# Who copies the masked queries of the fourth head: VectorE or ScalarE

## The chip, the cores and the metric

The kernel runs on one core of a Trainium2 chip. The metric is the device time of one execution in microseconds (us), as the median of several runs. One further execution was recorded by the hardware profiler; all rows below come from it.

## The reference, cut to what matters

One layer of an RWKV-6 network on an input of 4 sequences x 2048 tokens x 512 channels, followed by a feed-forward layer with ternary weights, each with a residual and a layer norm. The part that the change touches is the recurrence over tokens, with 16 heads of 32 channels:

```python
def step(S, inp):
    r_t, k_t, v_t, d_t = inp
    kv = k_t[..., :, None] * v_t[..., None, :]
    y = jnp.einsum('bhk,bhkj->bhj', r_t, S + u[None, :, :, None] * kv)
    S = d_t[..., None] * S + kv
    return (S, y)
```

Within a chunk of 64 tokens this is a triangular matrix of products of a query r_t and an earlier key k_s, weighted by the product of all decays d between s and t. Around it stand the token mixing (two small matrix products and a tanh), the projections r, k, v, g, the decay, a group norm, the gate and the output projection. The feed-forward part is x @ W_fc, gelu, layer norm, @ W_proj.

## The kernel before, in words

The 2048 tokens are cut into 32 tiles of 64 tokens, each for all 4 sequences (256 columns). Tiles run one after the other; all engines run the same loop over tiles, each with its own instruction list in a fixed order, and meet only through semaphores. In tile `it` the attention of this tile is interleaved by hand with the feed-forward part of tile `it - 1` (the calls `ffn.up`, `ffn.down`, `ffn.stats` and so on), so that TensorE has matmuls to run while the attention waits for other engines.

The triangular matrix of a chunk is built in levels. The first level (n = 1, matmuls `l1_0` and `l1_1`, L498) covers the diagonal and the nearest neighbours; then the levels n = 2, 4, 8, 16 (L515) and n = 32 (L537) each add the blocks between a left and a right half of 2n tokens. Before a level is multiplied, the queries in RM (right halves) are scaled in place by one more factor of decay and the keys in KM (left halves) likewise:

- `scale_right(i, n)` on VectorE (L1284, 128x512) scales the right halves of RM and counts up `r_scaled`. It has to wait until the copies of the level before have been taken from RM, so it waits for `rb_act` and `rb_dve`.
- `scale_left(i, n)` on VectorE (L1295, 128x512) scales the left halves of KM and counts up `k_scaled`.
- The scaled queries of a level are then copied into RB, where the four heads of a row group stand side by side with zeros between them (the "masked queries"). One copy moves one head: 32 partitions x 512 elements. In the kernel before, ScalarE copies heads 0, 1 and 2 (through the helper at L758) and VectorE copies head 3 (`queries`, L1274). Both wait for `r_scaled`, and for the matmuls that last read that half of RB (`w_full`).
- TensorE multiplies the level (L515) once `k_scaled`, `rb_act` and `rb_dve` allow it, with one part of the feed-forward's `ffn.down` (L698) behind each level.
- VectorE moves the result under a mask into A (`copy_predicated`, L1346) after `scale_right` of the next level but one, `scale_left` of the next and `queries`.

Behind the levels ScalarE copies the diagonal blocks and the l32 block into AB (`matrices`, L758), and TensorE runs l32 (L537), the state's part (`from_state`, L558), the turned keys (L546) and the chunk's part (`from_chunk`, L574).

The semaphore `rb_dve` counts 7 per tile before: 2 for the first level's even tokens (L1312, which multiply by u and stay on VectorE) and 5 for `queries`. `rb_act` counts 7 per tile as well: 2 for the odd tokens of the first level, 5 for the copies of the levels.

Also on ScalarE's list between the copies: `gate(0)` ahead of them, `ffn.up(0, 3)` (a gelu L937, four scalings L946, a square L948) behind the copies of i = 0, and `gate(1)` (L854) behind those of i = 1. On VectorE's list: the mask of the first level (L1326), `ffn.up` (four L1479 and an addition L1471) twice.

Of the kernel before, what the change touches and what calls it, by code (L numbers as in the profile page):

```python
# [22 lines left out]
HPG = 128 // HD  # L23
# [25 lines left out]
W_SEQ = [("l1_0", "dve"), ("l1_1", "dve"), ("l2", "dve"), ("l4", "dve"), ("l8", "dve"), ("l16", "dve"),  # L49
         ("l32", "act"), ("xt0", "dve"), ("xt1", "dve")]  # L50
# [58 lines left out]
def rwkv_ffn_kernel(nc, x_ch, x_tok, w_all, w1, w2a, w2b, td1, td2, par, wfc, wpj, ffn_wb, c_f32, c_mask, out,  # L109
                    tiles=TILES):  # L110
    with ExitStack() as ctx:
# [3 lines left out]
        def sem(name):  # L115
            return ctx.enter_context(nc.semaphore(name))
# [101 lines left out]
        w_full, w_act, w_dve = sem("w_full"), sem("w_read_act"), sem("w_read_dve")  # L218
# [10 lines left out]
        rb_act, rb_dve = sem("rb_act"), sem("rb_dve")  # L229
        r_scaled, k_scaled, tot_ready = sem("r_scaled"), sem("k_scaled"), sem("tot_ready")  # L230
# [14 lines left out]
        W = Ring(W_SEQ, 2, w_full, {"act": w_act, "dve": w_dve}, banks=W_BANKS)  # L245
# [8 lines left out]
        def cc(buf, c):  # L254

            return buf[:, c * COLS:(c + 1) * COLS]

        def halves(buf, n):

            v = buf.rearrange("p (q two n) -> p q two n", two=2, n=n)  # L260
            return v[:, :, 0, :], v[:, :, 1, :]

        def grow(v, n):

            return v.unsqueeze(2).broadcast_to([v.shape[0], v.shape[1], n])

        def rows(h):
            return slice(HD * h, HD * (h + 1))

        def level_queries(i, n, h):  # L270

            return (RB[i % 2][rows(h), :, h, :].rearrange("p c (q n) -> p c q n", n=n),
                    halves(RM[rows(h), :], n)[1].rearrange("p (c q) n -> p c q n", c=KC))

        NPL = len(LEVELS) + 2
# [78 lines left out]
        def _(pe):  # L354
# [11 lines left out]
            def against_second(v, n):  # L366

                pe.wait_ge(second_quantised, n + 1)
                part = SECOND_ORDER[n]
                for m in range(MH // 4 * part, MH // 4 * (part + 1)):  # L370
                    for h in (VHI, VLO):
                        mm = pe.matmul(psF[:, v, :], h[:, v, m:m + 1].broadcast_to([128, 128]), WPJ[:, m, :],
                                       start=(n == 0 and m == 0 and h is VHI), stop=(n == 3 and m == MH // 4 * part + 3 and h is VLO))
                if n == 3:
                    mm.then_inc(su_pe, 1)
# [43 lines left out]
            def tile(it, first, ffn):  # L419
# [70 lines left out]
                for p in range(PAIRS):  # L490
                    name = f"l1_{p}"
                    W.wait_free(pe, it, name, first)
                    pe.wait_ge(rb_dve, 7 * it + p + 1)
                    pe.wait_ge(rb_act, 7 * it + p + 1)
                    for c in range(KC):
                        for q in range(4):
                            o = 128 * p + BLK * q
                            mm = pe.matmul(psW[BLK * q:BLK * (q + 1), W.bank(name), 128 * c:128 * (c + 1)],  # L498
                                           cc(K1, c)[:, o:o + BLK], RB[p][:, c, :, BLK * q:BLK * (q + 1)],
                                           start=True, stop=True, skip_group_check=True)  # L500
                    mm.then_inc(w_full, 1)
# [4 lines left out]
                for i, n in enumerate(LEVELS):  # L506
                    name = f"l{n}"
                    W.wait_free(pe, it, name, first)
                    pe.wait_ge(k_scaled, NPL * it + i + 1)
                    pe.wait_ge(rb_act, 7 * it + i + 3)  # L510
                    pe.wait_ge(rb_dve, 7 * it + i + 3)
                    for c in range(KC):
                        for q in range(8):
                            o = 256 * (q // 4) + 64 * c
                            mm = pe.matmul(psW[BLK * (q % 4):BLK * (q % 4 + 1), W.bank(name), o:o + 64],  # L515
                                           cc(KM, c)[:, BLK * q:BLK * (q + 1)],
                                           RB[RB_SEQ[name]][:, c, :, 16 * q:16 * (q + 1)],
                                           start=True, stop=True, skip_group_check=True)
                    mm.then_inc(w_full, 1)
                    if ffn:  # L520
                        ffn.down(0, i)
                    if first and i < 2:
                        against_second(i, 0)

                pe.wait_ge(k_scaled, NPL * it + 5)
                pe.wait_ge(rb_act, 7 * it + 7)
                pe.wait_ge(rb_dve, 7 * it + 7)
                pe.wait_ge(r_scaled, NPL * it + 6)
                pe.wait_ge(p_act, P.read(it, "v1"))
                if not first:  # L530
# [225 lines left out]
        def _(act):  # L756
            def copy(o, i):
                return act.activation(o, i, ACT.Copy)  # L758
# [39 lines left out]
            def tile(it, first, ffn):  # L798
# [20 lines left out]
                for g in range(2):  # L819
                    act.wait_ge(p_full, P.full(it, f"k{g}"))  # L820
                    src = psP[:, P.bank(f"k{g}"), :]
# [30 lines left out]
                def gate(g):  # L852
                    act.wait_ge(p_full, P.full(it, f"g{g}"))
                    act.activation(G[:, 512 * g:512 * (g + 1)], psP[:, P.bank(f"g{g}"), :], ACT.Tanh, scale=0.5).then_inc(gate_tanh, 1)  # L854
# [4 lines left out]
                for i, n in enumerate(LEVELS + (BLK,)):  # L859
                    act.wait_ge(r_scaled, NPL * it + i + 1)  # L860
                    act.wait_ge(w_full, W.full(it, W_SEQ[i][0]))
                    for h in range(HPG - 1):
                        dst, src = level_queries(i, n, h)
                        e = copy(dst, src)
                    e.then_inc(rb_act, 1)
                    if i == 0 and ffn:
                        ffn.up(0, 3)
                    if i == 1:
                        gate(1)
# [49 lines left out]
            def feed_forward(j, before):  # L919
# [35 lines left out]
                return FeedForward(tokens=tokens, up=up, alone=alone)  # L955

            over_tiles(act, tile, feed_forward)

        @block.gpsimd
# [134 lines left out]
        def _(dve):  # L1094
            def after_wait(i):

                dve.memset(PAUSE[:, i:i + 1], 0.0)
# [128 lines left out]
            def tile(it, first, ffn):  # L1226
# [39 lines left out]

                if ffn:
                    ffn.up(0, 1)
                def queries(i, n):

                    dve.wait_ge(r_scaled, NPL * it + i + 1)
                    dve.wait_ge(w_full, W.full(it, W_SEQ[i][0]))
                    dst, src = level_queries(i, n, HPG - 1)
                    dve.tensor_copy(dst, src).then_inc(rb_dve, 1)  # L1274

                def scale_right(i, n):

                    tl = TOT[n].rearrange("p (q two) -> p two q", two=2)[:, 0, :]
                    right = halves(RM, n)[1]
                    dve.wait_ge(rb_act, 7 * it + i + 2)  # L1280
                    dve.wait_ge(rb_dve, 7 * it + i + 2)
                    if i:
                        dve.wait_ge(r_scaled, NPL * it + i)
                    dve.tensor_tensor(right, right, grow(tl, n), ALU.mult).then_inc(r_scaled, 1)  # L1284

                def scale_left(i, n):

                    tr = TOT[n].rearrange("p (q two) -> p two q", two=2)[:, 1, :]
                    if i == 0:
                        dve.wait_ge(k1_odd, it + 1)  # L1290
                    else:
                        dve.wait_ge(w_full, W.full(it, f"l{n}"))
                        dve.wait_ge(k_scaled, NPL * it + i)
                    left = halves(KM, n)[0]
                    dve.tensor_tensor(left, left, grow(tr, n), ALU.mult).then_inc(k_scaled, 1)  # L1295
# [20 lines left out]
                dve.wait_ge(tot_ready, NPL * it + 6)  # L1316
                scale_right(0, 1)
                scale_left(0, 1)
                queries(0, 2)
                if not first:  # L1320
                    dve.wait_ge(p_dve, P.read(it - 1, "rb1"))
                    dve.wait_ge(ab_diag, 2 * it)
# [7 lines left out]
                if ffn:  # L1330
                    ffn.up(0, 2)
                scale_right(1, 2)
                queries(1, 4)
                if ffn:
                    ffn.up(0, 3)
                for i, n in enumerate(LEVELS):
                    scale_right(i + 2, 2 * n)
                    scale_left(i + 1, n)
                    if i + 2 < NPL - 1:
                        queries(i + 2, 4 * n)  # L1340
                    av = A.rearrange("p (h q two n) -> p h q two n", two=2, n=n, h=2 * HEADS)[:, :, :, 1, :]
                    nq = 16 // n
                    data = psW[:, W.bank(f"l{n}"), :].rearrange("p (h q n) -> p h q n", h=2 * HEADS, n=n)
                    mask = CM[:, 16 * i:16 * (i + 1)].rearrange("p (q n) -> p q n", n=n).unsqueeze(1).broadcast_to([128, 2 * HEADS, nq, n])
                    after_wait(i)
                    dve.copy_predicated(av, mask, data).then_inc(w_dve, 1)  # L1346
                    dve.wait_ge(w_dve, W.read(it, f"l{n}"))
# [286 lines left out]
```

## Time and profile before

| | |
|---|---|
| time, median of 3 runs | 3046.74 us (3043.46 to 3048.01) |
| time of the profiled execution | 3045.84 us |
| span of the profiled execution, first to last instruction | 3044.0 us |
| mean granted TensorE clock | 0.99 |
| busy: TensorE, VectorE, ScalarE, GpSimd | 95%, 81%, 64%, 31% |

In the views, PE is TensorE, PEld its weight loads, DVE VectorE, ACT ScalarE, POOL GpSimd; L12 is line 12 of the kernel. Times in a timeline are us from the start of the span. The idle time in brackets is that of the engine just before the row, with the instruction that ended it. The busy share of TensorE counts overlapping matmuls and does not say that TensorE is at its peak.

### The profile page before, as it was taken

The numbers are of one execution on the slowest core, as the hardware profiler recorded it, in microseconds if no ns is written. First come the engines' busy times: TensorE is split into PE (matmuls) and PEld (weight loads), VectorE is DVE, ScalarE is ACT, GpSimd is POOL, SyncE is SP. The second block draws the span as 40 slices with busy tenths as digits, with TensorE's granted clock in tenths as the row PEclk, the third lists the DMA queues.
The fourth block names the chain that finished last, engine by engine and source line by source line (L and its number), as shares of the span: only waits on it lengthen the run. The fifth ranks groups of instructions, "written<-read, shape, count | busy, mean of one in ns | idle before, by whom it ended". The sixth has DMA issues, their size and how long they took to land.

```text
span 3044.0 us, 101639 instructions
## 1 busy us (share of the span) xinstructions
PE 2891.1 (95%) x40249; PEld 2119.7 (70%) x40249; DVE 2477.5 (81%) x5433; ACT 1937.0 (64%) x4095; POOL 936.3 (31%) x790
## 2 busy tenths in 40 slices
PE   4799999999999999999999999999999999999997
PEld 3476767777767777767777767777767777767775
DVE  6778888878888878788878788778888778888787
ACT  2466667766667666666666667666667666667664
POOL 4223333233333233333233332233332233332232
PEclk8899999999999999999999999999999999999999
DMA  5000000000000000000000000000000000000000
GB/s 217 16 16 16 23 16 20 19 23 16 23 16 20 19 23 16 23 12 23 19 23 16 23 12 23 19 23 16 23 13 23 19 23 16 23 13 20 23 23 15
DMA packets 22522, 73.40 MB, mean 24 GB/s; under 512 B 2804, under 2 KB 3060, under 8 KB 20468
## 3 DMA queue, kind: packets, MB, share of 16 engines
q1 hardware_dynamic: 22132, 67.10, 6.3%
q8 instruction: 379, 6.21, 0.8%
q14 instruction: 11, 0.09, 0.0%
HBM read 50.31 MB, written 16.78 MB: 22 GB/s over the span
## 4 chain that ended last, share of the span: by engine, by line
PE 62%; DVE 24%; issue 10%; ACT 3%; DVEq 1%; DMA 0%; SPq 0%; ACTq 0%; POOL 0%; POOLq 0%
PE psP L432 18%; PE psF L685 12%; PE psP L474 7%; PE psP L660 6%; PE psF L698 4%; DVE HIDDEN L1479 4%; DVE ARENA L1205 3%; PE psY L574 2%; PE psY L558 2%; DVE ARENA L1346 2%; DVE SUMS L1471 2%; DVE ARENA L1284 2%; PE psW L515 1%; DVE ARENA L1414 1%; DVE ARENA L1193 1%
## 5 line engine op out<-in xcount | busy, mean ns | idle before, releaser
L432 PE MATMUL psP<-ARENA,WALL 128*128 128x256 f32 x3072 | 697.0, 382 | 2.0 <-ACT ARENA L810 1.4
L758 ACT ACTIVATE ARENA<-ARENA 32x512 f32<-32x512 f32 (+3 forms) x930 | 524.4, 564 | 191.9 <-DVE ARENA L1284 95.3
L432 PEld LDWEIGHTS psP<-ARENA,WALL 128*128 128x128 f32 x3072 | 576.7, 191 | 79.5 <-POOL ARENA L996 2.6
L1479 DVE SCALAR_TENSOR_TENSOR HIDDEN<-GG,FWB,HIDDEN 128x128 f16<-128x128 f32 x1024 | 346.9, 399 | 283.4 <-ACT HIDDEN L946 278.2
L685 PE MATMUL psF<-XHI,WFC 128*128 128x128 f16 x4032 | 481.3, 220 | 1.7 <-DVE ST L1499 1.7
L698 PE MATMUL psF<-WPJ,HIDDEN 128*128 128x512 f16 x2016 | 472.7, 380 | 9.6 <-ACT GG L937 9.6
L685 PE MATMUL psF<-XLO,WFC 128*128 128x128 f16 x4032 | 479.7, 220 | 0.0
L982 POOL TENSOR_TENSOR MT<-ARENA 32x256 fp32r<-32x256 f32 x330 | 321.6, 975 | 446.2 <-ACT ARENA L758 417.5
L996 POOL TENSOR_TENSOR ARENA<-ARENA,XT 128x1024 f32<-128x1024 f32 x128 | 281.6, 2200 | 511.4 <-DVE ARENA L1205 511.4
L685 PEld LDWEIGHTS psF<-XHI,WFC 128*128 128x128 f16 x4032 | 392.0, 98 | 40.1 <-issue 32.5
L685 PEld LDWEIGHTS psF<-XLO,WFC 128*128 128x128 f16 x4032 | 396.0, 98 | 17.6 <-issue 10.3
L989 POOL TENSOR_TENSOR FV<-FV,CF 128x1 f32<-128x1 f32 x64 | 68.1, 1064 | 1004.2 <-DVE FV L1505 1004.2
L946 ACT ACTIVATE HIDDEN<-GG,FWB 128x128 f16<-128x128 f32 x1024 | 327.4, 390 | 25.5
L698 PEld LDWEIGHTS psF<-WPJ,HIDDEN 128*128 128x128 f16 x2016 | 182.2, 98 | 215.2 <-issue 13.9
L937 ACT ACTIVATE GG<-psF 128x512 f32<-128x512 f32 x252 | 149.9, 595 | 240.5 <-PE psP L432 135.9
L660 PE MATMUL psP<-WALL,ARENA 128*128 128x512 f32 x512 | 233.4, 598 | 1.9
L474 PE MATMUL psP<-WALL,ARENA 128*128 128x512 f32 x512 | 224.9, 592 | 0.0
L758 ACT ACTIVATE ARENA<-psP 128x256 f32<-128x256 f32 (+1 forms) x192 | 93.8, 528 | 179.7 <-PE psP L432 179.7
L937 ACT ACT_TABLE_LOAD x62 | 79.5, 1283 | 158.0 <-PE psP L474 153.0
L474 PEld LDWEIGHTS psP<-WALL,ARENA 128*128 128x128 f32 x512 | 94.9, 190 | 107.2 <-issue 107.2
L660 PEld LDWEIGHTS psP<-WALL,ARENA 128*128 128x128 f32 x512 | 92.3, 189 | 109.2 <-issue 91.9
L1205 DVE SCALAR_TENSOR_TENSOR ARENA<-psX,PAR,XX 128x256 f32<-128x256 f32 x324 | 140.9, 476 | 33.6 <-PE psX L410 33.6
(193 smaller groups left out, 5028.3 us busy)
## 6 DMA issues: line engine op xcount, KB each, us to landing
XT<-x_ch SPq DMA_DIRECT2D x33, 520.0 KB, 3.4
ARENA<-x_tok SPq DMA_DIRECT2D x32, 512.0 KB, 4.9
out<-OUTX SPq DMA_DIRECT2D x64, 256.0 KB, 2.0
WALL<-w_all SPq DMA_DIRECT2D x5, 1024.0 KB, 16.9
ARENA<-wfc SPq DMA_DIRECT2D x3, 1024.0 KB, 9.2
OUTX<-w2a SPq DMA_DIRECT2D x4, 256.0 KB
WPJ<-wfc SPq DMA_DIRECT2D x1, 1024.0 KB, 13.0
WPJ<-wpj SPq DMA_DIRECT2D x1, 1024.0 KB, 18.9
```

What stands on the lines that cost most here:

```text
L432: mm = pe.matmul(psP[:, P.bank(f"{name}{g}"), COLS * c:COLS * (c + 1)], WALL[:, w, k, 128 * (2 * g + c):128 * (2 * g + c + 1)], cc(XF[slot ...
L474: mm = pe.matmul(psP[:, P.bank(f"v{p}"), :], cc(XF[1], k)[:, 128 * p:128 * (p + 1)], WALL[:, W_V, k, :], start=(k == 0), stop=(k == KC - 1))
L660: mm = pe.matmul(psP[:, P.bank(f"wo{p}"), :], cc(YSB, k)[:, 128 * p:128 * (p + 1)], WALL[:, W_O, k, :], start=(k == 0), stop=(k == KC - 1))
L685: mm = pe.matmul(bank[:, 128 * m:128 * (m + 1)], WFC[:, k, 128 * (4 * g + m):128 * (4 * g + m + 1)], x[:, p, k, :], start=(k == 0 and part ...
L698: mm = pe.matmul(bank, h[:, m, :], WPJ[:, m, :], start=(m == 0 and h is HHI), stop=(m == MH - 1 and h is HLO))
L758: return act.activation(o, i, ACT.Copy)
L937: act.activation(GG[:, u % 2, 0, :], bank, ACT.Gelu).then_inc(f_act, 1)
L946: e = act.activation(HHI[:, k, :], GG[:, u % 2, 0, 128 * m:128 * (m + 1)], ACT.Copy, scale=FWB[:, 0, k:k + 1])
L982: pool.tensor_tensor(MT[f][rows(1 + 2 * (n % 2)), :], whole, high, ALU.subtract).then_inc(mt_low, 1)
L996: pool.tensor_tensor(v, v, xcur, ALU.add).then_inc(xf_ready, 1)
L1205: e = dve.scalar_tensor_tensor(out=cc(XF[(f + 1) % 2], k), in0=M_BANKS[M.bank(f"{name}{g}")][:, COLS * c:COLS * (c + 1)], scalar=PAR[:, k, ...
L1479: e = dve.scalar_tensor_tensor(out=HLO[:, k, :], in0=GG[:, u % 2, 0, 128 * m:128 * (m + 1)], scalar=FWB[:, 0, k:k + 1], in1=HHI[:, k, :], ...
```

## The change

ScalarE copies all four heads of a level's masked queries; VectorE's `queries` and its five calls per tile go. `rb_dve` now counts 2 per tile, and the waits for it in the levels go or are rewritten.

```diff
@@ tensor
-                    pe.wait_ge(rb_dve, 7 * it + p + 1)
+                    pe.wait_ge(rb_dve, 2 * it + p + 1)
...
                     pe.wait_ge(rb_act, 7 * it + i + 3)
-                    pe.wait_ge(rb_dve, 7 * it + i + 3)
...
                 pe.wait_ge(rb_act, 7 * it + 7)
-                pe.wait_ge(rb_dve, 7 * it + 7)
@@ scalar
                     act.wait_ge(r_scaled, NPL * it + i + 1)
                     act.wait_ge(w_full, W.full(it, W_SEQ[i][0]))
-                    for h in range(HPG - 1):
+                    for h in range(HPG):
                         dst, src = level_queries(i, n, h)
                         e = copy(dst, src)
                     e.then_inc(rb_act, 1)
@@ vector
-                def queries(i, n):
-
-                    dve.wait_ge(r_scaled, NPL * it + i + 1)
-                    dve.wait_ge(w_full, W.full(it, W_SEQ[i][0]))
-                    dst, src = level_queries(i, n, HPG - 1)
-                    dve.tensor_copy(dst, src).then_inc(rb_dve, 1)
-
                 def scale_right(i, n):
...
                     dve.wait_ge(rb_act, 7 * it + i + 2)
-                    dve.wait_ge(rb_dve, 7 * it + i + 2)
+                    dve.wait_ge(rb_dve, 2 * it + 2)
...
                 scale_left(0, 1)
-                queries(0, 2)
...
                 scale_right(1, 2)
-                queries(1, 4)
...
                     scale_left(i + 1, n)
-                    if i + 2 < NPL - 1:
-                        queries(i + 2, 4 * n)
```

## Rows read from the trace of the kernel before

**Rows 1.** The page: busy time of each engine, with its share of the span.

```profile
PE 2891.1 (95%) x40249; PEld 2119.7 (70%) x40249; DVE 2477.5 (81%) x5433; ACT 1937.0 (64%) x4095; POOL 936.3 (31%) x790
```

**Rows 2.** The chain that ended last: start, us, work.

```profile
1569.48 1.22 DVE SUMS L1471
...
1575.33 0.42 DVE ARENA L1274
...
1661.15 1.22 DVE SUMS L1471
```

**Rows 3.** Groups of instructions by line and shape, ScalarE and VectorE, whole span.

```profile
L758 ACT ACTIVATE ARENA<-ARENA 32x512 f32<-32x512 f32 x608 | 385.7, 634 | 183.6 <-DVE ARENA L1284 95.3 <-DVE ARENA L1346 66.0 <-PE psY L574 17.7
...
L1274 DVE COPY ARENA<-ARENA 32x512 f32<-32x512 f32 x160 | 67.8, 424 | 12.3 <-PE psW L498 8.1
```

**Rows 4.** Who waited for whom: us in total, times, longest.

```profile
DVE ARENA L1284 <- ACT ARENA L758: 14.8, 61, 1.5
...
DVE ARENA L1284 <- DVE ARENA L1346: 6.6, 30, 0.2
```

**Rows 5.** Timeline of ScalarE, levels of one middle tile: start, us, instructions.

```profile
1659.01 2.04 ACT L758 ACTIVATE ARENA<-ARENA 32x512 f32<-32x512 f32 x3
1661.08 0.60 ACT L937 ACTIVATE GG<-psF 128x512 f32<-128x512 f32 x1
...
1663.51 1.90 ACT L758 ACTIVATE ARENA<-ARENA 32x512 f32<-32x512 f32 x3
1665.43 0.60 ACT L854 ACTIVATE ARENA<-psP 128x512 f32<-128x512 f32 x1
...
1669.88 1.91 ACT L758 ACTIVATE ARENA<-ARENA 32x512 f32<-32x512 f32 x3 [1.59 <-DVE ARENA L1284]
1672.71 1.91 ACT L758 ACTIVATE ARENA<-ARENA 32x512 f32<-32x512 f32 x3 [0.92 <-DVE ARENA L1284]
1676.67 1.27 ACT L758 ACTIVATE ARENA<-ARENA 32x512 f32<-32x512 f32 x2 [2.05 <-DVE ARENA L1346]
1677.97 1.19 ACT L758 ACTIVATE ARENA<-psW 32x512 f32<-32x512 f32 x2
```

**Rows 6.** Timeline of VectorE in the same levels.

```profile
1665.66 0.68 DVE L1284 TENSOR_TENSOR ARENA<-ARENA,TOT 128x512 f32<-128x512 f32 x1
...
1669.08 0.69 DVE L1284 TENSOR_TENSOR ARENA<-ARENA,TOT 128x512 f32<-128x512 f32 x1 [0.22 <-DVE ARENA L1346]
...
1670.40 0.42 DVE L1274 COPY ARENA<-ARENA 32x512 f32<-32x512 f32 x1
1670.88 0.06 DVE L1097 MEMSET PAUSE<- 1x1 f32 x1
...
1671.90 0.69 DVE L1284 TENSOR_TENSOR ARENA<-ARENA,TOT 128x512 f32<-128x512 f32 x1 [0.22 <-ACT ARENA L758]
...
1674.72 0.69 DVE L1284 TENSOR_TENSOR ARENA<-ARENA,TOT 128x512 f32<-128x512 f32 x1 [0.22 <-ACT ARENA L758]
1675.34 0.68 DVE L1295 TENSOR_TENSOR ARENA<-ARENA,TOT 128x512 f32<-128x512 f32 x1
```

**Rows 7.** Timeline of TensorE, end of the same levels.

```profile
1670.61 1.10 PE L515 MATMUL psW<-ARENA 128*32 128x64 f32 x64 [0.44 <-DVE ARENA L1295]
...
1674.51 1.90 PE L698 MATMUL psF<-WPJ,HIDDEN 128*128 128x512 f16 x8
1676.55 1.08 PE L537 MATMUL psW<-ARENA 128*32 128x128 f32 x32
...
1679.30 1.08 PE L574 MATMUL psY<-ARENA,V 128*32 128x128 f32 x32
```

**Rows 8.** Windows: stretch, length, busy us of each engine, granted clock, DMA share, GB/s.

```profile
98.00:101.00 3.00, 1.57 (x67) 0.97 (x64) 2.78 (x6) 2.16 (x4) 0.00 (x0) 1.00 0.03 5
101.00:104.00 3.00, 1.21 (x68) 1.07 (x72) 2.77 (x8) 1.43 (x3) 0.00 (x0) 0.84 0.00 0
104.00:115.00 11.00, 9.08 (x233) 7.25 (x233) 6.89 (x11) 6.81 (x12) 1.97 (x2) 0.73 0.17 51
...
1664.40:1676.50 12.10, 11.57 (x289) 6.56 (x288) 11.15 (x21) 7.25 (x12) 0.00 (x0) 1.00 0.01 3
```

## The prediction, made before the changed kernel was run

> **What bounds the kernel now.** I read the page first: TensorE is busy for 95% of the span, VectorE for 81%, ScalarE for 64% [rows 1]. Read as averages these three numbers favour the change, since work goes from a full engine to an emptier one. They cover a whole tile, though, and the change sits in one stage of it. So the second view is the chain that ended last. It repeats every tile: the addition L1471 comes at 1569.48 and again at 1661.15, a pitch of 91.67 us, and in the level stage the chain runs through VectorE, with the copy L1274 on it [rows 2]. The third view is the list of waits: scale_right (L1284) waits for a ScalarE copy 61 times, 14.8 us in all, so about 0.24 us twice a tile, and for VectorE's own masked move 30 times [rows 4]. The fourth view, the timelines of one middle tile, says why.
>
> Take the round from one scale_right to the next. VectorE starts L1284 at 1669.08 and ends it at 1669.77. ScalarE starts its three copies at 1669.88, 0.11 us later, and ends them at 1671.79. VectorE starts the next L1284 at 1671.90, again 0.11 us later, and says that it had waited 0.22 us for ScalarE [rows 5, 6]. So the round is 0.69 + 0.11 + 1.91 + 0.11 = 2.82 us, closed on itself: the queries can only be scaled again when they have been copied, and copied when they have been scaled. The next round, 1671.90 to 1674.72, is 2.82 us too [rows 6]. In these two rounds ScalarE, the engine that is idle for 0.92 us and 1.59 us ahead of its copies [rows 5], sets the pace. Its idle time is time in which it waits for VectorE in the same loop, not time to spare. In the round before, 1665.66 to 1669.08, VectorE's own list sets it: that L1284 ended its wait on L1346 [rows 6].
>
> **The change part by part.** *Removed:* five VectorE copies per tile of 424 ns, 160 in all, 67.8 us [rows 3]. At a level the step from the copy to the next instruction is 1670.40 to 1670.88, 0.48 us [rows 6]. In the two rounds that ScalarE closes this frees time in which VectorE then waits longer, and is worth nothing there. In the round that VectorE closes it is worth up to 0.48 us.
>
> *Added:* a fourth ScalarE copy in each of five groups. Its price is the same shape at 634 ns [rows 3]; three in a row take 1.91 us [rows 5], 0.64 us each, so they do not overlap in the trace, and a group of four takes 2.55 us.
>
> The Trainium skill, page "ScalarE: Activation LUTs", section "What ACT_TABLE_LOAD costs", says that back-to-back ACTIVATEs overlap by about 93 ns. An estimate by that page: the fourth copy would cost 0.54 us instead of 0.64. The rows above differ from it for these 32-partition copies, and I go by the rows; the rival below prices the other reading.
>
> *The sum, walked through one tile.*
>
> Step 1, copies of i = 0 and i = 1. ScalarE is back to back from 1659.01 (the gelu follows at 1661.08, directly behind the copies' end at 1661.05) to the end of the copies of i = 1 at 1663.51 + 1.90 = 1665.41 [rows 5]. Two added copies move this end to about 1666.68, and scale_right(2) can start 0.11 us later, at 1666.79. It started at 1665.66 [rows 6]: +1.13 us. The cover was only 1665.66 - 1665.41 - 0.11 = 0.14 us. VectorE's own list ahead of it got 0.84 us shorter (two copies), but it no longer ends last.
>
> Step 2, the first round. Gate(1) takes 0.60 us behind the copies [rows 5] and is done at about 1667.3, ahead of the end of scale_right(2) at 1667.48, so it stays hidden. The new round is 0.69 + 0.11 + 2.55 + 0.11 = 3.46 us, so scale_right(3) starts at 1670.25 against 1669.08: +1.17. Here VectorE set the old round of 3.42 us, and the two prices cancel almost exactly: a longer ScalarE side takes over from a shortened VectorE side (3.42 - 0.48 = 2.94 us, now with 0.5 us of wait).
>
> Steps 3 and 4, the two rounds that ScalarE already closed: each grows from 2.82 to 3.46, +0.64. scale_right(4) is at 1673.71 (+1.81), scale_right(5) at 1677.17 (+2.45).
>
> Step 5, what is late next. Behind scale_right(5) stand scale_left(4) and the masked move of l16; ScalarE's two diagonal copies wait for that move (1676.67), then come two copies of the l32 block, 1677.97 + 1.19 = 1679.16, and TensorE's from_chunk (L574) started at 1679.30, 0.14 us behind [rows 5, 7]. So the delay of 2.45 us reaches TensorE's in-order list at L574 whole. On the way, l32 itself (L537) waited for the end of the down projection at 1674.51 + 1.90 = 1676.41; scale_left(4) ended at 1676.02 [rows 6, 7], so about 0.4 us of cover is there for l32, and TensorE now waits ahead of each level, as it does once already for 0.44 us [rows 7]. That cover does not help, since L574 is tied to ScalarE. What is queued behind L574 is everything else of the tile on TensorE; VectorE's outputs wait for L574, GpSimd's block copy and state decay too, and the next tile's first matmuls stand behind them on each list. No transfer is issued differently. I find no work behind the levels that is not itself behind L574 or l32, so nothing gives the delay back before the next tile's levels.
>
> Sum: 2.45 us x 32 tiles = 78 us (the first tile has no feed-forward part in it; I take it like the rest). Against the profiled execution: 3045.84 + 78 = 3124 us; that execution lies 0.9 us under the median of the runs, which changes nothing here.
>
> *Bounds of the sum.* Two places are less sure than the rounds: the 0.14 us of cover in step 1 and the cancelling in step 2. From below, if only the two rounds that ScalarE closes grow, 2 x 0.64 = 1.27 us per tile, 41 us. From above, if every one of five copies shows in full, 5 x 0.64 = 3.18 us, 102 us. The walk is nearer to the upper middle, because ScalarE is seen back to back in step 1.
>
> **The rivals.**
>
> *Early levels hide their copies* (3087 us). Speaks for it: VectorE also runs two blocks of feed-forward work there, and they get 0.84 us earlier. Against: those blocks wait for ScalarE's scalings, which move behind the added copy, and the cover is 0.14 us.
>
> *All five copies show* (3148 us). It would need step 2's round to gain nothing from VectorE's shorter list. The list is shorter by 0.48 us in that round, so this wants another wait that I do not see.
>
> *The copies overlap* (3109 us): the fourth costs 0.54 us. Then step 1 is 2 x 0.54 - 0.14 = 0.94, step 2 brings it to 0.89, steps 3 and 4 add 1.08: 1.97 us per tile, 63 us. Against it: three copies at 634 ns take 1.91 us, no less. The page named above is what speaks for it.
>
> *Faster* (about 3000 us). One mechanism: the VectorE copy leaves the chain at three levels a tile (the chain shows it at 1575.33 [rows 2]), and ScalarE's fourth copy is hidden. Then a round is 0.45 us shorter, three rounds, 1.4 us per tile, 45 us. It decides at the point where ScalarE's group of four fits in the shorter VectorE round: 2.82 - 0.48 = 2.34 us, less 0.69 and 0.22 for scale_right and the two hand-overs, 1.43 us, so 0.36 us per copy. The trace has 0.64.
>
> *TensorE's clock falls in the stage* (about 3230 us). Now 11.57 us of matmuls stand in 12.10 us at a granted clock of 1.00; with 2.45 us more the share is 0.80. In the first tile the clock held 1.00 at 1.57 us of 3, then fell to 0.84 and, in the 11 us behind, 0.73 [rows 8], which is a mixture of the levels 2.4 and 1.2 GHz. If each tile lost as much as those 14 us did, 0.25 x 14 = 3.5 us more, it would be 107 us on top. Against: the share had dropped to about a half for 6 us there, and here each round of 3.46 us still holds some 2.9 us of matmuls.
>
> **How the numbers follow.** The walk as it stands: 0.70, its own range 3112 to 3136 (0.15 us of cover or hand-over per tile is 5 us, and three such places can add). Copies overlapping: 0.07. All five showing: 0.07. Early levels hidden: 0.08. Clock: 0.04. Faster: 0.03. That some wait not seen in the rows makes it come out even: 0.01. The range 3104 to 3150 takes in the first three, 0.84. Slower by over 0.2% (6 us, about what a measurement of this kernel can tell from no change): 0.70 + 0.07 + 0.07 + 0.08 + 0.04 = 0.96; within it 0.01; faster 0.03.
>
> **What the profile after would show.** Right: groups of four copies of 2.55 us on ScalarE; scale_right waiting for ScalarE three to four times a tile instead of two, in total some 75 to 100 us instead of 14.8; rounds of 3.46 us between the last three scale_rights; TensorE idle ahead of the levels; a pitch of 94.1 us per tile; the copy L1274 gone from VectorE and its busy time 68 us less, ScalarE's 101 us more; the rest of the tile unchanged in length. Wrong: copies shorter than 0.6 us in a group, an l32 that starts less than 2 us later against the start of the levels, a stage behind L574 that shrinks, or a granted clock under 1.00 in the stage.

## The result, and the profile after

The changed kernel takes 3111.64 us (median of 4 runs, 3108.69 to 3112.46) against 3047.34 us for the kernel before (median of 4 runs here): ratio 1.0214, 95% interval 1.0201 to 1.0227, or 64.3 us slower. The forecast was 3124 us and 78 us, in the range 3104 to 3150. Sign and place were right; the size was too large by a fifth, and, as the experiments show, some of the reasons given for it were wrong.

The page and the views of the changed kernel that answer to [rows 1], [rows 3], [rows 4] and the last of [rows 8]; scale_right is now L1275, ScalarE's copy L756:

```profile
PE 2893.9 (93%) x40249; PEld 2118.2 (68%) x40249; DVE 2412.9 (78%) x5273; ACT 2039.0 (66%) x4255; POOL 937.1 (30%) x790
```

```profile
L756 ACT ACTIVATE ARENA<-ARENA 32x512 f32<-32x512 f32 x768 | 487.3, 635 | 153.5 <-DVE ARENA L1333 63.7 <-DVE ARENA L1275 57.5 <-PE psY L572 21.5
```

```profile
DVE ARENA L1275 <- ACT ARENA L756: 132.6, 122, 2.6
```

```profile
1700.10:1714.30 14.20, 11.77 (x289) 6.58 (x289) 9.88 (x20) 10.48 (x17) 0.00 (x0) 1.00 0.01 2
```

160 more copies at 635 ns are 102 us of ScalarE; VectorE is busy 65 us less. scale_right waits for ScalarE 122 times instead of 61, 132.6 us instead of 14.8. The level stage grew by about 2 us, at a granted clock of 1.00 as before. Its timelines, one middle tile, ScalarE, then VectorE (scale_right, and scale_left(4), L1286, in the last row), then TensorE:

```profile
1694.80 2.71 ACT L756 ACTIVATE ARENA<-ARENA 32x512 f32<-32x512 f32 x4
...
1698.25 1.28 ACT L944 ACTIVATE HIDDEN<-GG,FWB 128x128 f16<-128x128 f32 x4
...
1699.96 2.53 ACT L756 ACTIVATE ARENA<-ARENA 32x512 f32<-32x512 f32 x4
1702.52 0.60 ACT L852 ACTIVATE ARENA<-psP 128x512 f32<-128x512 f32 x1
1703.25 2.55 ACT L756 ACTIVATE ARENA<-ARENA 32x512 f32<-32x512 f32 x4
1706.63 2.54 ACT L756 ACTIVATE ARENA<-ARENA 32x512 f32<-32x512 f32 x4 [0.84 <-DVE ARENA L1275]
1710.01 2.54 ACT L756 ACTIVATE ARENA<-ARENA 32x512 f32<-32x512 f32 x4 [0.83 <-DVE ARENA L1275]
```

```profile
1702.52 0.69 DVE L1275 TENSOR_TENSOR ARENA<-ARENA,TOT 128x512 f32<-128x512 f32 x1 [0.68 <-ACT ARENA L756]
...
1705.83 0.69 DVE L1275 TENSOR_TENSOR ARENA<-ARENA,TOT 128x512 f32<-128x512 f32 x1 [0.75 <-ACT ARENA L756]
...
1709.21 0.69 DVE L1275 TENSOR_TENSOR ARENA<-ARENA,TOT 128x512 f32<-128x512 f32 x1 [1.44 <-ACT ARENA L756]
...
1712.59 0.69 DVE L1275 TENSOR_TENSOR ARENA<-ARENA,TOT 128x512 f32<-128x512 f32 x1 [1.45 <-ACT ARENA L756]
1713.20 0.68 DVE L1286 TENSOR_TENSOR ARENA<-ARENA,TOT 128x512 f32<-128x512 f32 x1
```

```profile
1703.95 1.10 PE L514 MATMUL psW<-ARENA 128*32 128x64 f32 x64 [0.88 <-DVE ARENA L1286]
...
1714.30 1.08 PE L535 MATMUL psW<-ARENA 128*32 128x128 f32 x32 [0.74 <-DVE ARENA L1286]
...
1717.17 1.08 PE L572 MATMUL psY<-ARENA,V 128*32 128x128 f32 x32 [0.17 <-ACT ARENA L756]
```

The groups of four take 2.54 us as forecast, so copies do not overlap. But the round is 1712.59 - 1709.21 = 3.38 us, not 3.46: ScalarE ends at 1706.63 + 2.54 = 1709.17, and VectorE starts 0.04 us later, not the 0.11 us that the prediction had read out of [rows 5, 6].

To see all tiles at once, the starts of four instructions were taken from the timelines of each run and averaged over 28 tiles, the fourth to the 31st (us): from the first gate, `gate(0)`, to scale_right(2), the three rounds between scale_rights, from scale_right(5) to VectorE's first `outputs`, and the pitch of a tile. The rest of the tile, 69.5 us, stayed within 0.1 us in every run. Differences in the text are taken before rounding and can lie 0.01 us off the table.

| run | gate to (2) | (2) to (3) | (3) to (4) | (4) to (5) | (5) to outputs | pitch |
|---|---|---|---|---|---|---|
| before | 7.13 | 3.42 | 2.83 | 2.82 | 5.87 | 91.60 |
| after | 8.21 | 3.31 | 3.38 | 3.38 | 5.72 | 93.55 |
| e1, two heads on ScalarE late | 7.13 | 3.42 | 2.82 | 2.82 | 5.86 | 91.57 |
| e2, no VectorE copy | 6.89 | 2.77 | 2.74 | 2.75 | 6.18 | 90.84 |
| e3, early groups | 8.21 | 3.48 | 2.90 | 2.90 | 5.84 | 92.92 |
| e4, late groups | 7.12 | 3.30 | 3.38 | 3.38 | 5.88 | 92.60 |
| e5, early groups, same waits | 8.21 | 3.42 | 2.83 | 2.82 | 5.92 | 92.74 |
| e6, all groups, same waits | 8.21 | 3.31 | 3.38 | 3.38 | 5.84 | 93.70 |
| e7, own wait moved | 7.13 | 2.99 | 2.77 | 2.75 | 5.85 | 91.02 |
| e8, GpSimd, all groups | 7.46 | 2.76 | 2.74 | 2.74 | 5.98 | 91.25 |
| e9, after, own wait moved | 8.21 | 3.30 | 3.38 | 3.38 | 5.72 | 93.55 |
| e10, GpSimd late, own wait moved | 7.12 | 2.66 | 2.75 | 2.74 | 6.07 | 90.91 |
| e11, after, same partitions | 7.35 | 2.95 | 3.03 | 3.03 | 5.73 | 91.71 |

After against before: +1.08, -0.11, +0.56, +0.56, -0.14, in all +1.95 us per tile; times 32 that is 62 of the 64.3 us. (The span grew by 66.5 us; the profiled execution of before reached the first gate at 84.94 us, those of all others at 86.4 to 87.4, so nearly 2 us of that lie in the set-up of one execution.)

### The profile page after: what moved, and what is told of

Read it like the earlier page. It is cut to its first block, busy times and chain, and to the rows that moved or that the text cites. A ratio compares the mean times of both kernels' runs of the same rounds, so it can differ in the third digit from the quotient of the medians.

```text
span 3110.5 us, 101260 instructions
## 1 busy us (share of the span) xinstructions
PE 2893.9 (93%) x40249; PEld 2118.2 (68%) x40249; DVE 2412.9 (78%) x5273; ACT 2039.0 (66%) x4255; POOL 937.1 (30%) x790
## 4 chain that ended last, share of the span: by engine, by line
PE 49%; ACT 20%; DVE 17%; issue 12%; DMA 0%; ACTq 0%; DVEq 0%; SPq 0%; POOL 0%; POOLq 0%
ACT ARENA L756 14%; PE psP L432 13%; PE psF L683 10%; PE psP L474 7%; PE psP L658 6%; ACT HIDDEN L944 3%; DVE ARENA L1203 3%; DVE ARENA L1275 2%; DVE HIDDEN L1466 2%; PE psY L572 2%; PE psF L696 2%; ACT GG L935 2%; DVE ARENA L1191 1%; DVE ARENA L1401 1%; DVE SUMS L1455 1%
## 5 line engine op out<-in xcount | busy, mean ns | idle before, releaser
L756 ACT ACTIVATE ARENA<-ARENA 32x512 f32<-32x512 f32 (+2 forms) x1090 | 626.4, 575 | 161.7 <-DVE ARENA L1333 63.7
L1466 DVE SCALAR_TENSOR_TENSOR HIDDEN<-GG,FWB,HIDDEN 128x128 f16<-128x128 f32 x1024 | 358.0, 411 | 315.2 <-ACT HIDDEN L944 311.1
L944 ACT ACTIVATE HIDDEN<-GG,FWB 128x128 f16<-128x128 f32 x1024 | 327.2, 390 | 25.5
L1275 DVE TENSOR_TENSOR ARENA<-ARENA,TOT 128x512 f32<-128x512 f32 x160 | 110.7, 692 | 141.0 <-ACT ARENA L756 132.6
L756 ACT ACTIVATE ARENA<-psP 128x256 f32<-128x256 f32 (+1 forms) x192 | 93.8, 528 | 178.0 <-PE psP L432 178.0
L514 PEld LDWEIGHTS psW<-ARENA 128*32 128x32 f32 x8192 | 120.8, 110 | 111.3 <-issue 111.3
L514 PE MATMUL psW<-ARENA 128*32 128x64 f32 x8192 | 140.9, 220 | 54.3 <-DVE ARENA L1286 52.8
```

Of the source, the lines that this page charges most:

```text
L944: e = act.activation(HHI[:, k, :], GG[:, u % 2, 0, 128 * m:128 * (m + 1)], ACT.Copy, scale=FWB[:, 0, k:k + 1])
L1466: e = dve.scalar_tensor_tensor(out=HLO[:, k, :], in0=GG[:, u % 2, 0, 128 * m:128 * (m + 1)], scalar=FWB[:, 0, k:k + 1], in1=HHI[:, k, :], ...
```

## The experiments

Two readings of the late rounds were set against each other. The prediction (theory B below) let ScalarE close them. The rows after suggested theory A: VectorE's own list closed them, with a wait that the trace had put down to ScalarE. This is the row ahead of the wait in the kernel before, VectorE's timeline:

```profile
1670.95 0.73 DVE L1346 COPY_PREDICATED ARENA<-CM,psW 128x512 f32<-128x512 uint32 x1
```

The masked move ends at 1671.68. VectorE then waits for its own semaphore (`dve.wait_ge(w_dve, ...)`), and scale_right starts at 1671.90, 0.22 us later. In the round before, where [rows 6] name L1346 as the releaser, the gap is 0.22 us too. ScalarE's copies had ended at 1671.79.

**e1, two heads on ScalarE in the last two groups.**

```diff
-                    for h in range(HPG - 1):
+                    for h in range(HPG - 1 if i < 3 else HPG - 2):
```

> The kernel before, but ScalarE copies only two heads instead of three in the last two groups (i = 3 and 4), VectorE still head 3; head 2 of these two groups is left out. Theory A (VectorE closes the last two rounds, by its own list and its 0.22 us wait for its own masked move; ScalarE's copies end about 0.08 us earlier than needed): rounds from scale_right(3) to (5) stay at 2.82 us, the time stays at 3047 us within 4. Theory B (as predicted: ScalarE closes these rounds): without ScalarE's 0.64 us they fall to what VectorE's list takes without a wait, 2.60 us, 0.44 us per tile, 3033 us.

Measured: 3045.37 us, ratio 0.9997 (0.9988 to 1.0007). ScalarE's groups are down to 1.27 us and the rounds are where they were. ScalarE, VectorE and the list of waits of this run (scale_right is L1292, the masked move L1354):

```profile
1669.96 1.27 ACT L764 ACTIVATE ARENA<-ARENA 32x512 f32<-32x512 f32 x2 [1.59 <-DVE ARENA L1292]
```

```profile
1671.03 0.73 DVE L1354 COPY_PREDICATED ARENA<-CM,psW 128x512 f32<-128x512 uint32 x1
1671.98 0.69 DVE L1292 TENSOR_TENSOR ARENA<-ARENA,TOT 128x512 f32<-128x512 f32 x1 [0.22 <-DVE ARENA L1354]
```

```profile
DVE ARENA L1292 <- DVE ARENA L1354: 19.9, 90, 0.2
```

The same 0.22 us ahead of scale_right, now 90 times and all put down to the masked move. Theory B falls.

**e2, VectorE's copies left out.** `queries` returns at once, and `rb_dve` counts 2 per tile; nobody copies head 3.

> The kernel before without VectorE's five copies, ScalarE still three heads; head 3 is left out. It prices the removed half of the change alone. Theory A: the last two rounds fall from 2.82 to 0.69 + 0.11 + 1.91 + 0.03 = 2.75 us, where ScalarE closes them; the round from scale_right(2) to (3) falls from 3.42 to about 2.8. Theory B: they stay at 2.82 and the earlier round falls to 2.94. In both TensorE (1.03 + 1.83 us per level) is then the next limit, so the time falls by about 0.6 us per tile to some 3025 us.

Measured: 3022.26 us, ratio 0.9922 (0.9905 to 0.9939). The last two rounds are 2.74 and 2.75, so ScalarE's three copies close a round 0.08 us below VectorE's 2.82. VectorE's copies had cost 24 us where they were; that much of a faster kernel was real, but not with a fourth copy on ScalarE.

**e3, the change in the groups i = 0 and 1 only.**

```diff
-                    for h in range(HPG - 1):
+                    for h in range(HPG if i < 2 else HPG - 1):
...
+                    if i not in DQ:
+                        return
...
-                    dve.wait_ge(rb_dve, 7 * it + i + 2)
+                    dve.wait_ge(rb_dve, rb_of(it, i - 1))
```

The two lines on `DQ` stand in `queries`, with `DQ = (2, 3, 4)`. `rb_dve` counts 5 per tile, and `rb_of` gives the value to wait for; TensorE's waits for `rb_dve` are renumbered in the same way.

> The change only in the groups i = 0 and 1: ScalarE copies four heads there, three in the later groups, where VectorE keeps head 3. Theory A: scale_right(2) comes 1.09 us later, the rounds behind keep 3.42, 2.82, 2.82; up to 0.14 us is given back at the outputs: 0.95 to 1.09 us per tile, 3078 to 3082 us. Theory B (the predicted walk): 1.13 us per tile, 3083 us. Where early levels hide their copies it would stay at 3047.

Measured: 3086.85 us, ratio 1.0134 (1.0117 to 1.0151). The first step is +1.08 as after the whole change. But the rounds behind it, in which nothing was moved, are longer by 0.06, 0.08 and 0.08 us, which neither theory had. VectorE's idle time in them went from 0.22 to 0.29 us (L1354 is the masked move):

```profile
1690.65 0.69 DVE L1292 TENSOR_TENSOR ARENA<-ARENA,TOT 128x512 f32<-128x512 f32 x1 [0.28 <-DVE ARENA L1354]
...
1693.55 0.69 DVE L1292 TENSOR_TENSOR ARENA<-ARENA,TOT 128x512 f32<-128x512 f32 x1 [0.29 <-ACT ARENA L764]
```

**e4, the change in the groups i = 2, 3 and 4 only.** As e3 with the groups exchanged: `DQ = (0, 1)`, and ScalarE copies three heads where i < 2, four behind.

> The change only in the groups i = 2, 3 and 4: ScalarE copies four heads there, three in the first two, where VectorE keeps head 3. Theory A: the round from scale_right(2) to (3) goes from 3.42 to 3.30 us, the next two from 2.82 to 3.38, 0.14 us is given back at the outputs: 0.87 us per tile, 3075 us. Theory B (the predicted walk): +0.04, +0.64, +0.64 us, 1.32 us per tile, 3089 us.

Measured: 3080.32 us, ratio 1.0114 (1.0097 to 1.0131). Rounds of 3.30, 3.38 and 3.38 as theory A had them; the 0.14 us at the outputs is not given back, which is why it is 5 us slower than theory A's number.

**e5, the early groups with the waits of before.** The copies are those of e3. What differs from e3 is how the semaphore counts, and with it the values that are waited for:

```diff
-                    e.then_inc(rb_dve, 1)
+                    e.then_inc(rb_dve, 3 if p else 1)
```

> The early half of the change again (ScalarE four heads in groups i = 0 and 1), but VectorE's first-level semaphore is raised by three at once instead of counting anew, so that every wait keeps the value, and the text, that it has in the kernel before. Theory A (the extra 0.06 to 0.08 us per round that the early half showed is the arithmetic of the new wait value on VectorE's list): rounds back at 3.42, 2.82, 2.82, the whole 1.09 us later per tile, 3081 us. Rival: it is the memory traffic or the later start that stretches these rounds; then they stay at 3.48 and 2.90 and the time at 3087.

Measured: 3083.66 us, ratio 1.0120 (1.0103 to 1.0137); rounds back at 3.42, 2.83, 2.82. So the stretched rounds of e3 come from the new counting, 0.22 us per tile. That it is the computing of one more value on VectorE's list is the likely reason, but only argued: in the kernel before, `rb_act` and `rb_dve` are waited for at the same value, 7 * it + i + 2, and in e3 at two. A value of its own is not enough: in e2 the wait for `rb_dve` has one too, 2 * it + 2 in every round, and where VectorE's own wait closes a round there, the gap is 0.22 us again (1655.89 to 1656.11):

```profile
1654.57 1.32 DVE L1354 COPY_PREDICATED ARENA<-CM,psW 128x512 f32<-128x512 uint32 x1
...
1656.11 0.69 DVE L1292 TENSOR_TENSOR ARENA<-ARENA,TOT 128x512 f32<-128x512 f32 x1 [0.22 <-ACT ARENA L764]
```

The time is 3 us above theory A's number; 5.92 us to the outputs, against 5.87, accounts for about half of that.

**e6, the whole change with the waits of before.** `range(HPG)`, no `queries`, the first level raises `rb_dve` by six at once, all old waits stay.

> The whole change, but with all of TensorE's and VectorE's waits for the VectorE semaphore kept as in the kernel before (the first level raises it by six at once), so that only the copies move. Theory A (the 0.14 us that the changed kernel gives back behind the levels comes from the waits that TensorE's list lost): from scale_right(5) to the outputs it takes 5.87 us again instead of 5.72, the time is 3112 + 0.14 x 32 = 3116 us. Rival (it comes from the shorter VectorE list or from TensorE's cover): 5.72 us and 3112.

Measured: 3115.74 us, ratio 1.0222 (1.0205 to 1.0239), against 1.0214 for the change; the intervals overlap, so the rows have to decide. The tile is 0.14 us longer, 0.11 us of it on the way to the outputs. VectorE's scale_left(4) and TensorE's l32 in e6:

```profile
1715.51 0.68 DVE L1295 TENSOR_TENSOR ARENA<-ARENA,TOT 128x512 f32<-128x512 f32 x1
```

```profile
1716.72 1.08 PE L537 MATMUL psW<-ARENA 128*32 128x128 f32 x32 [0.74 <-DVE ARENA L1295]
```

l32 starts 0.53 us behind the end of scale_left(4) (1716.19), in the changed kernel 0.42 us (1713.88 to 1714.30); TensorE had been idle for 0.74 us in both, and only the wait for `rb_dve` ahead of l32 is one more in e6. So most of what the changed kernel gives back behind the levels is the waits that TensorE's list lost, not the moved copy.

**e7, VectorE's own wait moved, on the kernel before.**

```diff
+                    if i:
+                        dve.wait_ge(w_dve, W.read(it, f"l{LEVELS[i - 1]}"))
                     after_wait(i)
                     dve.copy_predicated(av, mask, data).then_inc(w_dve, 1)
-                    dve.wait_ge(w_dve, W.read(it, f"l{n}"))
+                dve.wait_ge(w_dve, W.read(it, "l16"))
```

> The kernel before, VectorE's wait for its own masked move put behind the next scale_right and scale_left, ahead of the next masked move. Theory A (this wait, not ScalarE, closes the last two rounds): they fall from 2.82 to 2.75 us, where ScalarE closes them, and the round from scale_right(2) to (3) from 3.42 to about 3.2; 0.3 us per tile, 3036 us. Theory B (ScalarE closes them): they stay at 2.82, only the earlier round falls; 3040 us.

Measured: 3028.67 us, ratio 0.9939 (0.9922 to 0.9956), more than either theory had. The last rounds fall to 2.77 and 2.75, where ScalarE closes them: its copies end at 1659.48 + 1.91 = 1661.39 and scale_right starts at 1661.42. ScalarE, then VectorE:

```profile
1659.48 1.91 ACT L758 ACTIVATE ARENA<-ARENA 32x512 f32<-32x512 f32 x3 [1.20 <-DVE ARENA L1284]
```

```profile
1657.52 1.33 DVE L1348 COPY_PREDICATED ARENA<-CM,psW 128x512 f32<-128x512 uint32 x1
1658.64 0.73 DVE L1284 TENSOR_TENSOR ARENA<-ARENA,TOT 128x512 f32<-128x512 f32 x1
...
1660.54 0.73 DVE L1348 COPY_PREDICATED ARENA<-CM,psW 128x512 f32<-128x512 uint32 x1
1661.42 0.69 DVE L1284 TENSOR_TENSOR ARENA<-ARENA,TOT 128x512 f32<-128x512 f32 x1
```

The earlier round falls from 3.42 to 2.99: without the wait scale_right starts 0.21 us before the masked move ends (1658.64 against 1658.85) instead of 0.22 us behind it.

**e8, GpSimd copies head 3 in all groups.**

```diff
+                        pool.wait_ge(r_scaled, NPL * it + i + 1)
+                        pool.wait_ge(w_full, W.full(it, W_SEQ[i][0]))
+                        dst, src = level_queries(i, n, HPG - 1)
+                        pool.tensor_tensor(dst, src, one, ALU.mult).then_inc(rb_dve, 1)
```

> GpSimd copies head 3 in all five groups (as a multiplication by one), ScalarE three heads, VectorE none. GpSimd is idle in the levels, and its nearest row, a 32x512 multiplication, takes 1.26 us: 0.69 + 0.11 + 1.26 + 0.1 = 2.2 us, shorter than ScalarE's 2.75, so ScalarE closes the rounds as in the run without VectorE's copies: about 3022 us. Rival: the two engines slow each other, or GpSimd's copy of this shape costs 1.9 us or more (twice the 0.975 us of its 32x256 rows): rounds of 2.9 us or more, 3047 us or slower.

Measured: 3035.63 us, ratio 0.9958 (0.9942 to 0.9975). The rounds are those of e2. What is missing to 3022 us is in the first step, 7.46 against 6.89 us. VectorE there (the third row is the first of the four in the second), and GpSimd:

```profile
1653.59 1.14 DVE L1486 SCALAR_TENSOR_TENSOR HIDDEN<-GG,FWB,HIDDEN 128x128 f16<-128x128 f32 x4
...
1656.77 1.82 DVE L1486 SCALAR_TENSOR_TENSOR HIDDEN<-GG,FWB,HIDDEN 128x128 f16<-128x128 f32 x4 [0.31 <-ACT HIDDEN L946]
1656.77 1.03 DVE L1486 SCALAR_TENSOR_TENSOR HIDDEN<-GG,FWB,HIDDEN 128x128 f16<-128x128 f32 x1 [0.31 <-ACT HIDDEN L946]
```

```profile
1656.62 1.04 POOL L1022 TENSOR_TENSOR ARENA<-ARENA,CF 32x512 f32<-32x512 f32 x1 [3.63 <-DVE ARENA L1295]
```

Four VectorE instructions that take 1.14 us alone took 1.82 us while GpSimd's copy ran from 1656.62 to 1657.66. All of the stretch is in the first of them: it started 0.15 us behind GpSimd's and ended 0.15 us behind it, at 1657.80, after 1.03 us; the other three took 0.34 us each.

**e9, VectorE's own wait moved, on the changed kernel.** The edit of e7.

> The changed kernel, VectorE's wait for its own masked move put behind the next scale_right and scale_left, as in the run on the kernel before. Theory A (in the changed kernel ScalarE's four copies close every round, VectorE is ready long before): the same edit that gave 19 us on the kernel before gives nothing here, 3112 us within 3, rounds of 3.31, 3.38, 3.38. Rival (the wait costs its 0.22 us in either kernel, three times a tile): 3091 us.

Measured: 3110.59 us, ratio 1.0211 (1.0194 to 1.0228). The edit that is worth 19 us on the kernel before is worth nothing here: ScalarE closes all rounds.

**e10, GpSimd in the groups i = 2 to 4, VectorE in the first two, the own wait moved.** The edits of e8, for these groups alone, and of e7.

> GpSimd copies head 3 in the groups i = 2, 3 and 4 only, VectorE in the first two, ScalarE three heads, and VectorE's wait for its own masked move is moved as well. GpSimd's copy beside VectorE's feed-forward block stretched four instructions from 1.14 to 1.82 us in the run with all five groups; without it scale_right(2) should come 0.33 us earlier, at 7.13 us behind the gate, the rounds at 2.7 to 2.75: a pitch of about 90.8 us and 3021 us, unless TensorE's own 2.86 us per level takes over sooner, 3024 to 3027 us.

Measured: 3025.29 us, ratio 0.9930 (0.9914 to 0.9947), the lowest median of a version that copies every head. It beats both kernels, but its lead of 3 us over e7 is not clear of the noise (0.9939, the intervals overlap). The rounds fall to 2.66 to 2.74 us, about as expected, and the time is that of the expectation's second case; TensorE's timeline shows why:

```profile
1656.51 1.10 PE L515 MATMUL psW<-ARENA 128*32 128x64 f32 x64
1657.55 1.90 PE L698 MATMUL psF<-WPJ,HIDDEN 128*128 128x512 f16 x8
1659.38 1.10 PE L515 MATMUL psW<-ARENA 128*32 128x64 f32 x64
1660.41 1.90 PE L698 MATMUL psF<-WPJ,HIDDEN 128*128 128x512 f16 x8
1662.24 1.10 PE L515 MATMUL psW<-ARENA 128*32 128x64 f32 x64
```

A level every 2.86 us with no idle time in between: TensorE's own work is the next limit, and the outputs come 6.07 us behind scale_right(5) instead of 5.87.

**e11, the changed kernel with all four copies on the same partitions.**

```diff
-                        dst, src = level_queries(i, n, h)
+                        dst, src = level_queries(i, n, h, rows(0))
```

> The changed kernel, but all four of ScalarE's copies of a group read and write the first 32 partitions (head 0's rows, into the four heads' places), instead of a new set of 32 partitions each; the masked queries of heads 1 to 3 are left out. Theory A (copies of one group do not overlap because each goes to other partitions than the one before): now they overlap like the four 128-partition scalings of the feed-forward part, whose 390 ns take 1.28 us together, so by 0.09 us each; a group falls from 2.54 to about 2.26 us, and with two groups in the first step and three rounds the tile by about 1.4 us, 3067 us. Rival (32-partition or strided copies never overlap): groups of 2.54 us and 3112 us.

Measured: 3051.43 us, ratio 1.0012 (1.0002 to 1.0021). The group of four falls from 2.54 to 2.19 us, more than expected; the last rounds to 3.03 us. ScalarE of this run, timeline, group by shape, and the four copies of the first row (ns of one, least, median and longest):

```profile
1671.54 2.19 ACT L756 ACTIVATE ARENA<-ARENA 32x512 f32<-32x512 f32 x4 [0.84 <-DVE ARENA L1275]
```

```profile
L756 ACT ACTIVATE ARENA<-ARENA 32x512 f32<-32x512 f32 x768 | 435.7, 625 | 152.0 <-DVE ARENA L1275 66.6 <-DVE ARENA L1333 63.8 <-PE psY L572 20.8
```

```profile
L756 ACT ACTIVATE ARENA<-ARENA x4: 612/612/629, 1671.5 to 1673.1; 32x512 f32<-32x512 f32 x4
```

The four take 629 + 3 x 612 = 2465 ns one by one and 2.19 us together: three of them start 0.09 us before the one ahead has ended. In the changed kernel they start 0.01 us behind its end. So the same number of copies, of the same size, costs 60 us less when they do not step through the partitions. Reading and writing partitions were changed together, so which of the two matters is open. As a kernel it is of no use, since each head has its own partitions.

## Why the prediction was right, and where it was not

The place and the mechanism hold: the level stage is a loop between VectorE's scaling and the copies, the fourth copy on ScalarE makes it longer in every tile, TensorE waits ahead of the levels, and almost nothing gives it back. The copy's price of 0.64 us, without overlap, holds too (2.54 us for four). Step by step, us per tile:

| step | forecast | measured |
|---|---|---|
| 1, to scale_right(2) | +1.13 | +1.08 |
| 2, round (2) to (3) | +0.04 | -0.11 |
| 3, round (3) to (4) | +0.64 | +0.56 |
| 4, round (4) to (5) | +0.64 | +0.56 |
| 5, behind the levels | 0 | -0.14 |
| sum | 2.45 | 1.95 |

*Steps 1 to 4* were too long through one wrong reading: "In these two rounds ScalarE [...] sets the pace." These rounds were closed by VectorE's list, whose wait for its own masked move ends 0.22 us behind it, while ScalarE was done 0.08 us earlier than it had to be. e1 shows it (less ScalarE work, same rounds), e2 and e7 show the size of that slack (2.75 us when ScalarE closes, 2.82 when VectorE does). The new round is 0.69 + 0.11 + 2.54 + 0.04 = 3.38 us in steps 3 and 4, 0.08 us less than the 3.46 forecast. In step 2, where ScalarE comes straight from the gate, the first hand-over is short too (scale_right ends at 1703.21, the copies start at 1703.25): 3.31 us, 0.15 us less. The misreading came from a label: the trace puts a wait down to the releaser that came last among several, and three gaps of 0.22 us, two with ScalarE's name and one with VectorE's, were one and the same wait. The 0.11 us that it took for ScalarE's hand-over went into step 1 as well: there scale_right(2) started 0.03 us behind the copies (1699.96 + 2.53 = 1702.49, then 1702.52), and the step came out at 1.08 us, not 1.13.

*Step 5* is mis-sized by 0.14 us: "so nothing gives the delay back". What it said of from_chunk (L574) holds: it starts 4.58 us behind scale_right(5) in both kernels (mean of the 28 tiles). But VectorE's outputs do not hang on it alone. They come 4.01 us behind the start of l32 in both, along VectorE's own list, and l32 itself came closer to the end of scale_left(4): 0.42 us instead of 0.56. The prediction had put this distance down to the down projection, "about 0.4 us of cover". The diff also takes five waits per tile from TensorE's list, four in the levels and one ahead of l32, and e6, which keeps them, has 0.53 us there, 0.11 of the 0.14. The prediction counted no instruction of TensorE's among the removed parts.

*The signs.* The groups of four and the 122 waits, nearly four a tile, came as listed; the rounds were 3.31 to 3.38 us instead of 3.46, the pitch 93.55 instead of 94.1, and the waits longer in all, 132.6 us instead of 75 to 100. Two of the signs of being wrong appeared, by small amounts, both from step 5: l32 came 1.96 us later against the start of the levels, where under 2 us was named (14.17 against 12.21 us, mean of the 28 tiles), and the stage from L574 to the outputs shrank from 1.29 to 1.14 us.

*The rivals.* "Copies overlap" named 3109 us, and 3111.6 is what came; its mechanism is nevertheless wrong here, since four copies take 2.54 us, each 0.01 us behind the one before. A right time is no proof of a reason. "Early levels hide their copies" is ruled out by e3 and e5 (the early half alone costs 36 us with the old waits), "all five show" by the rounds. "Faster" was half there: e2 prices VectorE's copies at 24 us, which the fourth ScalarE copy, closing every round, eats with 64 on top. The clock stayed at 1.00 in the stage with TensorE busy for 11.77 of 14.20 us.

## What to carry to other kernels

A work share between two engines in a closed loop is judged by the loop's round, not by busy shares: ScalarE was at 64%, and its fourth copy still showed in nearly every round. When several gaps ahead of one instruction have the same length, look for one cause that they share, such as a wait of the engine for itself, before believing the releaser's name; then test by shortening the named releaser, as e1 does. A wait can be put behind independent work: here a moved wait gained 19 us, while the moved copy lost 64.

## What the runs showed of the hardware that was not expected

ScalarE copies of 32x512 that go to other partitions than the one before did not overlap with it (four take 2.54 us); on the same partitions they did, by 0.09 us each (e11: 2.19 us). The diagonal blocks' copies of e11, which still change partitions, kept 0.01 us between them. The four 128-partition scalings of L944 take 1.28 us at 390 ns each (327.2 us for 1024), so 0.09 us each too. Both overlaps are the 93 ns of the Trainium skill, page "ScalarE: Activation LUTs", section "What ACT_TABLE_LOAD costs"; the page does not tell the exception, and for the copies of this kernel the measurement decides. For VectorE alone the Trainium skill's page "VectorE: DVE Perf Modes", section "Two Vector instructions with no wait between them", describes an instruction that is held until all earlier ones have finished when it starts on another group of 32 partitions; e11 shows the like on ScalarE.

VectorE's wait for its own last instruction cost 0.43 us in one place: 0.22 us behind its end instead of 0.21 us before it (e7). One wait fewer on TensorE's list ahead of l32 was worth 0.11 us (e6 against the changed kernel). And with a semaphore that counts anew, so that its wait has a value of its own that changes from round to round, VectorE's gap was about 0.07 us longer each time (e3 against e5); why is not shown.
